# Routed tokens written to their experts' parts of DRAM during the batch attention instead of being gathered by the expert stage

**Trace summary.** One profiled execution on the slowest core, in us unless ns is written; L12 is line 12 of the kernel. 1 busy time (PEld: TensorE's weight loads), 2 busy tenths in 40 slices (PEclk: granted clock), 3 DMA queues, 4 the chain that ended last, 5 costly groups with the idle time before them and its releaser, 6 DMA issues. The chain is left out here.

```text
span 1086.2 us, 24978 instructions
## 1 busy us (share of the span) xinstructions
PE 898.1 (83%) x5505; PEld 643.4 (59%) x5505; DVE 865.1 (80%) x2699; ACT 644.1 (59%) x1629; POOL 766.7 (71%) x643
## 2 busy tenths in 40 slices
PE   3799999999968858889898886388997559999894
PEld 2556666666546635555555554256776458777773
DVE  3589999999968958889898988678566868777775
ACT  1555555554349947676767664388764827656662
POOL 3288888888832249999999997598861027777774
PEclk9899999999989989999999999699999789999997
DMA  8340000000000050000000000633442424333320
GB/s 233 97 131 1 0 0 0 0 0 0 1 4 0 1 154 11 10 19 10 19 10 19 19 11 29 175 89 101 102 101 69 129 77 131 97 98 100 102 84 20
DMA packets 67647, 61.21 MB, mean 56 GB/s; under 512 B 8132, under 2 KB 54672, under 8 KB 67570
## 3 DMA queue, kind: packets, MB, share of 16 engines
q1 hardware_dynamic: 59602, 41.61, 14.0%
q0 software_dynamic: 6816, 18.17, 5.8%
q10 hardware_dynamic: 1152, 0.52, 0.2%
HBM read 30.90 MB, written 21.43 MB: 48 GB/s over the span
## 5 line engine op out<-in xcount | busy, mean ns | idle before, releaser
L464 PE MATMUL a_pS<-a_kv,utri 128*128 128x360 f32 (+3 forms) x768 | 263.1, 479 | 18.6 <-POOL a_kv L455 10.0
L455 POOL TENSOR_TENSOR a_kv<-a_qk,a_vv 128x1152 f32<-128x1152 f32 (+1 forms) x128 | 264.4, 2066 | 13.2 <-DVE a_qk L429 13.2
L464 PEld LDWEIGHTS a_pS<-a_kv,utri 128*128 128x128 f32 x768 | 135.5, 189 | 99.7 <-issue 24.3
L560 POOL TENSOR_TENSOR a_tt<-a_tt 128x576 f32<-128x576 f32 (+1 forms) x128 | 157.1, 1227 | 48.2 <-DVE a_tt L544 43.5
L544 DVE TENSOR_TENSOR a_tt<-a_pS,a_qk 128x360 f32<-128x360 f32 (+3 forms) x384 | 180.7, 525 | 9.6 <-PE a_pS L464 6.6
L1834 POOL DMA_INDIRECT x_yl<-ys,row x71 | 71.2, 1002 | 77.0 <-SPq L1844 55.6
L572 DVE TENSOR_REDUCE a_nd<-a_tt 128x144 f32<-128x720 f32 (+3 forms) x128 | 104.2, 814 | 0.0
L510 ACT ACTIVATE a_tt<-a_pI 128x144 f32<-128x144 f32 (+1 forms) x96 | 40.1, 418 | 105.5 <-PE a_pI L472 105.5
L1840 POOL DMA_INDIRECT out_dram<-x_o,row_z x71 | 73.1, 1029 | 27.7 <-issue 18.7
L503 PEld LDWEIGHTS a_pO<-wgate,a_yT 128*128 128x128 f32 x256 | 44.8, 193 | 75.3 <-issue 45.5
L1780 PE MATMUL x_pZ<-w,x_hT 128*128 x568 | 79.8, 284 | 9.6 <-issue 6.2
(11 more groups left out here) (284 smaller groups left out, 2256.6 us busy)
## 6 DMA issues: line engine op xcount, KB each, us to landing
ys<-gw SPq DMA_DIRECT2D x16, 256.0 KB, 3.7
X<-xs SPq DMA_DIRECT2D x16, 256.0 KB, 5.0
kx<-m_kc SPq DMA_DIRECT2D x64, 64.0 KB, 2.0
ys<-X SPq DMA_DIRECT2D x16, 256.0 KB, 2.5
ax<-m_pc SPq DMA_DIRECT2D x64, 64.0 KB, 2.0
ys<-U SPq DMA_DIRECT2D x16, 256.0 KB
xs<-X SPq DMA_DIRECT2D x15, 256.0 KB, 2.3
w<-in_L_ffn_W_dram SPq DMA_DIRECT2D x1, 2048.0 KB, 12.0
```

Source lines behind the costliest of these rows:

```text
L455: pool.tensor_tensor(kv[:, t % 2, :, :, :], kk.unsqueeze(2).to_broadcast([P, H, J, D]), vv[:, t, :, :].unsqueeze(3).to_broadcast([P, H, J, ...
L464: pe.matmul(pS[c][:, 0:(h1 - h0) * SC], K.utri[:, :], flat[:, h0 * SC:h1 * SC], start=True, stop=True).then_inc(u_done, 1)
L560: pool.tensor_tensor(tt[:, t % 2, :, :, D // 2:D], tt[:, t % 2, :, :, D // 2:D], tt[:, t % 2, :, :, 0:D // 2], ALU.add).then_inc(half_done, 1)
```

**Timings so far.**

| what | value |
| --- | --- |
| median of 3 runs | 1088.47 us |
| the profiled execution's own time, and its span | 1088.03 us, 1086.2 us |
| busy over the span: PE, DVE, ACT, GpSimd | 83%, 80%, 59%, 71% |
| a late step of the batch attention (scores eviction on DVE, 803.40 to 811.33) | 7.93 us |
| GpSimd in each such step: L1198, L1192, L1181, L1186, L1177 | 1.40, 1.30, 1.28, 1.28, 1.27 us |
| its wait for DVE's maximum (L1274) over the 16 steps | 22.9 us |
| the last group's statistics begin on DVE, after which come choice and table | 842.93 us |
| the table's last instruction on DVE (L1671) | 883.36 us |
| first expert product on PE (L1754) | 891.10 us |
| busy from 900 to 1086: PE, DVE, ACT, GpSimd | 157, 139, 106, 134 us of 186 |

**Computes.**

```python
def _L1_ffn_ref(x, Wqkv, bqkv, Wo, bo, g1, be1, g2, be2, Wg, W1, b1, W2, b2):
    def _moe(x, Wg, W1, b1, W2, b2):
        xf = x.reshape(S * B, D)
        logits = xf @ Wg.T
        idx = jnp.argmax(logits, axis=-1)
        out = jnp.zeros_like(xf)
        for e in range(E):
            m = (idx == e)[:, None].astype(xf.dtype)
            h = jax.nn.relu(xf @ W1[e] + b1[e])
            out = out + m * (h @ W2[e] + b2[e])
        return out.reshape(S, B, D)
    y = _layer_norm(x + _mha(x, Wqkv, bqkv, Wo, bo), g1, be1)
    z = _layer_norm(y + _moe(y, Wg, W1, b1, W2, b2), g2, be2)
    return z
...
h = _layernorm(x, axis=-1) * (1 + cb) + sb
x = x + gb * _L1_ffn_ref(h, ...)
```

**Modification.** The position of a token in its expert's list is now computed for two groups at a time inside the attention's steps (`vec_spread`, `vec_rstd`, `vec_choose`, `pe_rank`, `vec_dest`), and GpSimd scatters each tile's rows, with the token's number, its reciprocal deviation and its shift as three more numbers (387 in all), into its expert's part of `ys` (`pool_rows`, four indirect DMAs a group, seven steps behind; seven groups are left for after the loop). The table of token numbers and the gathers go. In the expert stage the sync engine loads a slot's 128 consecutive rows by a plain DMA from an address in a register, ACT normalises them (`act_yn`), and GpSimd has one scatter a slot and one small copy of the places for four slots. GpSimd loses one addition of a bias in each step (`pool_h3`), which is folded into other constants, and subtracts the maximum in place.

```diff
-                    rows = A["ys"][1:1 + B * T, :].rearrange("(g n p) f -> g p n f", p=P, n=4)
-                    for g in range(NT // 4):
-                        sp.dma_start(rows[g][:, :, 2 * P:], K.gw[:, :].unsqueeze(1).to_broadcast([P, 4, P])).then_inc(gw_out, 16)
...
-        def pool_h3(pool, g):
-            pool.wait_ge(h_ready, g + 1)
-            pool.tensor_tensor(K.U[:, ds(4 * g, 4), :], h[:, :, :], over(K.bo[:, :]), ALU.add).then_inc(h3_ready, 1)
+            wait(pool, h_T, g - UG + 1)
+            wait(pool, u_ready, g - UG + 1)
+            pool.tensor_tensor(U[:, held(g), :], xn[:, :, :], over(K.tab[:, 0, :]), ALU.add).then_inc(h_ready, 1)
...
+            pool.tensor_tensor(sm[:, :, :], sm[:, :, :], mx[:, :].unsqueeze(2).to_broadcast([P, 16, 32]),
+                            ALU.subtract).then_inc(s2_ready, 1)
...
+        def vec_spread(v, link, r):
+            mean0, m20, mean1, m21 = (ubn[:, :, i] for i in (1, 2, 4, 5))
+            v.wait_ge(bn_done, 8 * r + 8)
+            wait(v, std_done, r)
+            v.tensor_copy(S[:, pair(r), 3 * P], ids[:, 8 * r:8 * r + 8]).then_inc(rstd_done, 1)
+            link(v.tensor_tensor(udiff[:, :], mean0, mean1, ALU.subtract))
+            link(v.tensor_tensor(uvar[:, :], m20, m21, ALU.add))
+            link(v.scalar_tensor_tensor(out=ustd[:, :], in0=udiff[:, :], scalar=P / 4.0, in1=udiff[:, :],
+                                        op0=ALU.mult, op1=ALU.mult))
+            v.tensor_tensor(uvar[:, :], uvar[:, :], ustd[:, :], ALU.add).then_inc(var_done, 1)
+            link(v.tensor_tensor(udiff[:, :], mean0, mean1, ALU.add))
+        def act_std(act, r):
+            act.wait_ge(var_done, r + 1)
+            act.activation(ustd[:, :], uvar[:, :], ACT.Sqrt, bias=K.eps[:, 0:1], scale=1.0 / P).then_inc(std_done, 1)
+        def vec_rstd(v, link, r):
+            v.wait_ge(std_done, r + 1)
+            v.reciprocal(S[:, pair(r), 3 * P + 1], ustd[:, :]).then_inc(rstd_done, 1)
+            v.wait_ge(rstd_done, 3 * r + 2)
+            v.scalar_tensor_tensor(out=S[:, pair(r), 3 * P + 2], in0=udiff[:, :], scalar=-0.5, in1=S[:, pair(r), 3 * P + 1],
+                                   op0=ALU.mult, op1=ALU.mult).then_inc(rstd_done, 1)
+        def vec_choose(v, link, r):
+            ties = tie[:, :].unsqueeze(1).to_broadcast([P, 8, E])
+            v.wait_ge(l_ps, 2 * r + 2)
+            wait(v, pos_ps, r)
+            link(v.tensor_tensor(lg[:, :, :], pL[:, 0:8 * E].rearrange("p (n e) -> p n e", e=E),
+                                 by_e(S[:, pair(r), 3 * P + 1]), ALU.mult))
+            link(v.tensor_tensor(lg[:, :, :], lg[:, :, :], c8[:, :].unsqueeze(1).to_broadcast([P, 8, E]), ALU.add))
+            link(v.tensor_reduce(best[:, :], lg[:, :, :], AX.X, ALU.max))
+            link(v.tensor_tensor(pick[:, :, :], lg[:, :, :], by_e(best[:, :]), ALU.is_ge))
+            link(v.tensor_tensor(pick[:, :, :], pick[:, :, :], ties, ALU.mult))
+            link(v.tensor_reduce(first[:, :], pick[:, :, :], AX.X, ALU.max))
+            link(v.tensor_tensor(hot[:, :, 1:9].rearrange("p e n -> p n e"), ties, by_e(first[:, :]), ALU.is_equal))
+            v.tensor_tensor_scan(upto[:, :, :].rearrange("p e n -> p (e n)"), reset[:, :, :].rearrange("p e n -> p (e n)"),
+                                 hot[:, :, :].rearrange("p e n -> p (e n)"), 0.0, ALU.mult, ALU.add).then_inc(hot_ready, 1)
+        def pe_rank(pe, r):
+            pe.wait_ge(hot_ready, r + 1)
+            pe.matmul(pos, before[:, :], hot[:, :, 1:9], start=True, stop=False)
+            pe.matmul(pos, ones[:, :], upto[:, :, 0:8], start=False, stop=True).then_inc(pos_ps, 1)
+        def vec_dest(v, link, r):
+            v.wait_ge(pos_ps, r + 1)
+            wait(v, hot_ready, r + 1)
+            v.tensor_tensor(pick[:, :, :], pos.rearrange("p e n -> p n e"), hot[:, :, 1:9].rearrange("p e n -> p n e"), ALU.mult)\
+             .then_inc(pos_read, 1)
+            v.wait_ge(pos_read, r + 1)
+            link(v.tensor_reduce(posf[:, :], pick[:, :, :], AX.X, ALU.add))
+            if r >= 2:
+                for g in (2 * r - 4, 2 * r - 3):
+                    v.wait_ge(rows_out[g % RG], 64 * (g // RG + 1))
+            v.tensor_copy(dest[:, r % 2, :], posf[:, :]).then_inc(dest_ready, 1)
+            if r < G // 2 - 1:
+                link(v.tensor_copy(hot[:, :, 0], upto[:, :, 8]))
+        def pool_rows(pool, g):
+            pool.wait_ge(dest_ready, g // 2 + 1)
+            pool.wait_ge(rstd_done, 3 * (g // 2) + 3)
+            pool.wait_ge(u_ready, g + 1)
+            pool.wait_ge(xb_in[g % RG], 16 * (g // RG + 1))
+            for t in range(4):
+                at = 4 * (g % 2) + t
+                pool.indirect_dma_start(out=A["ys"], out_offset=bass.IndirectOffsetOnAxis(
+                                            ap=dest[:, g // 2 % 2, at:at + 1], axis=0),
+                                        in_=S[:, 4 * (g % RG) + t, :], in_offset=None, bounds_check=E * CAP - 1, oob_is_err=False)\
+                    .then_inc(rows_out[g % RG], 16)
...
+            if s >= 7 and s % 2 == 1:
+                vec_dest(v, link, (s - 7) // 2)
+            if s >= 5 and s % 2 == 1:
+                vec_rstd(v, link, (s - 5) // 2)
+            if s >= 6 and s % 2 == 0:
+                vec_choose(v, link, (s - 6) // 2)
             if there(s - 3):
                 vec_u(v, s - 3)
                 vec_stats(v, s - 3)
+            if s >= 4 and s % 2 == 0:
+                vec_spread(v, link, (s - 4) // 2)
...
         def pool_step(pool, s):
             if there(s + 3):
-                pool_h3(pool, s + 3)
                 pool_xb(pool, s + 3)
             if there(s):
                 pool_shift(pool, s)
             if there(s + 4):
                 pool_h(pool, s + 4)
+            if there(s - 7):
+                pool_rows(pool, s - 7)
...
-                for q in range(8):
-                    n, at = slice(8 * q, 8 * q + 8), 8 * (q % 2)
-                    wait(v, row_ps, q - 1)
-                    v.tensor_tensor(K.X[:, at:at + 8, :], b_of[:, n].unsqueeze(2).to_broadcast([P, 8, P]),
-                                    iota[:, :].unsqueeze(1).to_broadcast([P, 8, P]), ALU.is_equal).then_inc(at_b_done, 1)
...
+                for g in range(G - 7, G):
+                    pool_rows(pool, g)
+                for i in range(RG):
+                    pool.wait_ge(rows_out[i], 64 * ((G - 1 - i) // RG + 1))
...
+        def sp_rows(sp, j):
+            at = sp.value_load(slot_row[0:1, j:j + 1], min_val=0, max_val=E * CAP + P * (SLOTS - NT - 1))
+            wait(sp, yn_ready, j - ROWS + 1)
+            wait(sp, o_ready, j - ROWS + 1)
+            if j >= ROWS:
+                sp.wait_ge(place_ready, (j - ROWS) // 4 + 1)
+            sp.dma_start(yl[:, j % ROWS, :], A["ys"][ds(at, P), :]).then_inc(y_in[j % ROWS], 16)
+        def act_yn(act, j):
+            y_arrived(act, j)
+            wait(act, y_T, j - 3)
+            wait(act, yg_ready, j - 3)
+            r = j % ROWS
+            act.activation(yn[:, j % 4, :], yl[:, r, 0:P], ACT.Identity, bias=yl[:, r, 3 * P + 2:3 * P + 3],
+                           scale=yl[:, r, 3 * P + 1:3 * P + 2]).then_inc(yn_ready, 1)
...
-        def pool_gather(pool, j):
-            wait(pool, o_ready, j - ROWS + 1)
-            wait(pool, y_T, j - ROWS + 1)
-            pool.indirect_dma_start(out=yl[:, j % ROWS, :], out_offset=None, in_=A["ys"],
-                                    in_offset=bass.IndirectOffsetOnAxis(ap=row[:, j:j + 1], axis=0))\
-                .then_inc(y_in[j % ROWS], 16)
+        def pool_places(pool, r):
+            n, at = min(4, SLOTS - 4 * r), 4 * r % ROWS
+            for j in range(4 * r, 4 * r + n):
+                y_arrived(pool, j)
+            pool.tensor_copy(place[:, 4 * r:4 * r + n], yl[:, at:at + n, 3 * P]).then_inc(place_ready, 1)
 
         def pool_scatter(pool, j):
             pool.wait_ge(o_ready, j + 1)
-            pool.indirect_dma_start(out=token_rows, out_offset=bass.IndirectOffsetOnAxis(ap=row_z[:, j:j + 1], axis=0),
+            pool.wait_ge(place_ready, j // 4 + 1)
+            pool.indirect_dma_start(out=token_rows, out_offset=bass.IndirectOffsetOnAxis(ap=place[:, j:j + 1], axis=0),
                                     in_=o[:, j % 4, :], in_offset=None, bounds_check=B * T - 1, oob_is_err=False)\
                 .then_inc(z_out[j % 4], 16)
...
-                for j in range(AHEAD):
-                    pool_gather(pool, j)
+                pool_places(pool, 0)
                 for j in range(SLOTS):
-                    if j + AHEAD < SLOTS:
-                        pool_gather(pool, j + AHEAD)
-                    if j >= 5:
-                        pool_scatter(pool, j - 5)
-                for j in range(SLOTS - 5, SLOTS):
+                    if j % 4 == 0 and j + 4 < SLOTS:
+                        pool_places(pool, j // 4 + 1)
                     pool_scatter(pool, j)
```

More of the change, by code:

```diff
@@ L41 @@
 SLOTS = 71
+CAP = B * T + P
+ROW = 3 * P + 3
```

(114 more changed lines are left out.)

231 lines of the change are left out of this document (80 added, 151 removed).

**After the run.** Run time went up by 6.6%.

The changed kernel takes 1160.9 us (1159.3 to 1163.3 in eight runs) against 1088.7 us of the kernel before; the ratio is 1.0659, with a 95% interval of 1.064 to 1.0678. The profiled execution has a span of 1159.0 us against 1086.2, so 72.8 us are to be found.

What follows compares the result with a forecast made beforehand. The prediction took GpSimd to bound the expert stage. Savings of 21 us on slots, 8 at the end and 4 from an earlier expert start made 33, of which 31 were counted: 1057 us, range 1033 to 1080.

Steps and rivals of the forecast that it cites:

- four with less tensor work, where DVE's added 2.5 us a step bounds, cost 3: Batch attention: four of the nine steps with scatters, bounded by DVE's added work, lengthen the loop by 3 us in all.
- the five full steps: Batch attention steps with scatters and full tensor work: 10.4 us each against 7.9, costing 12 us together.
- The loop was to end 10 us later: Batch attention: costs of 12 and 3 us, less some 5 from the lost addition, delay the loop's end by 10 us.
- 10.4 us of GpSimd's work: Batch attention, a step with scatters: 5.2 us of scatters and 5.25 us of tensor work on GpSimd, against 7.9 before.
- The way to a slower kernel: Scatters stretch all nine attention steps to 13 us, experts stay at 2.4 us by DVE: about 1105 us; slower given 0.10.
- the 1.4 us a step of waiting for the maximum: Batch attention before the change: GpSimd's wait of 1.4 us a step, which the added scatters would overrun.
- 2.1 us a slot: Expert stage: expected pace without gathers on GpSimd, against a mean of 2.4; 21 us saved over 71 slots.
- 29 were forecast: Expert stage: 21 us saved by the faster slots and some 8 us more at the end.
- the 8 us: End of the expert stage: some 8 us saved where GpSimd's scatters lag behind the last products.
- the 2.4 us taken: Expert stage before the change: mean slot time between paces of 1.89 and 2.67 us.
- 28 scatters were put at 36 us: After the attention loop: GpSimd's remaining scatters take 36 us; with 11 more, experts start near 887 us against 891, 4 saved.

**Why the prediction was wrong.**

The forecast was a gain of 31 us (1057 us, 1033 to 1080); the change costs 72 us, and the kernel takes 1160.9 us.

**The main cause is the place of the routing work in DVE's queue.** In the changed kernel's batch attention DVE's addition of the attention's output, which frees the one PSUM bank that PE needs for its next output product, stands behind the new choice of experts, and that waits for logits that PE makes in the same step, or for a square root on ACT. So PE waited 35.2 us for this addition in ten steps, and the steps grew from 7.85 to 13.03 us, 52 of the 73 us. With the addition and its statistics moved ahead of the routing operations, nothing else, that wait went (0.8 us were left) and the kernel took 1135.6 us; with PE's product for the ranks, which waits for DVE's choice, moved one step on as well, it took 1128.8 us. The clock made it worse: the 1008 products of the ten steps kept PE busy for 94.4 us at a granted clock of 0.79, where the kernel before had 75.3 us at 0.98; with both operations moved it was 83.3 us at 0.89. How much of these 52 us is the clock's wasn't separated.

**The step that failed** is the one that counted DVE's new work as a load: "four with less tensor work, where DVE's added 2.5 us a step bounds, cost 3", and nothing for it in the five full steps, put at 12 us by GpSimd's work alone. The work is of about that size (in the ten steps DVE was busy 71.3 instead of 48.1 us), but pieces of it wait for other engines, and what stands behind them in DVE's queue waits too: in one such step the addition began 5.4 us after the softmax's transposition (813.68 to 819.05 us), which it followed at once before. The loop was to end 10 us later; its last subtraction came at 902.2 instead of 828.3 us, and of these 73.9 us 51.8 are the ten steps.

**GpSimd's share was sized rightly.** A step with scatters was put at 10.4 us of GpSimd's work. With scatters alone in the kernel before, at the same load, a full step took 10.25 us and the kernel 1099.5 us, 0.8% more. With the order mended, the ten steps still take 17.9 us more than before; some 10 of them are this load, if it costs the same there, and the rest wasn't separated; the waits left in those steps are DVE's for the square root on ACT (13.1 us) and PE's for DVE's reading of the ranks (9.4 us). The way to a slower kernel that the forecast named, steps of 13 us since GpSimd holds back the subtraction, had the right length and the wrong cause: GpSimd waited 38.3 us in those ten steps for the maximum. One reading beside the 10.4 us was off without harm: the 1.4 us a step of waiting for the maximum is a mean, and 19.2 of the 22.9 us lay in the last three steps of the kernel before; in a full step GpSimd waited 1.3 us for ACT's normalisation instead.

**The expert stage was read rightly, and its gain was lost to the same kind of fault.** GpSimd did set the pace there: before, it waited only 10 us for others in the stage, and without the gathers it waits 102 us. The forecast of 2.1 us a slot came from each engine's work. But the new normalisation stood in ACT's queue behind a relu that waits for PE, and PE's transposition of the slot after next waits for that normalisation: 2.43 us a slot, and 189.9 us for the stage against 195.3. With the normalisation put ahead of the relu the stage took 161.6 us, 2.04 a slot, and the kernel 1131.6 us: a gain of 33.7 us on the stage before, where 29 were forecast. Of those, the 8 us "at the end, where GpSimd's scatters lag behind the last products" were no part of it: the last product began 16.6 us ahead of the end before (1069.65 of 1086.2) and 16.8 after (1142.21 of 1159.0), and 16.8 with the order mended too. The stage before was slower on average than the 2.4 us taken, from 890.9 to 1070.8 us, or 2.53 a slot. So the two errors about cancel, and that 29 is near 33.7 is in part luck.

**A late start was not seen at all**, and cost 19.9 us up to the first subtraction. Waits for the tables and for the gate rows stood ahead of the first step, and seven writes of padding ahead of the first copy of keys in the sync engine's queue. With the waits at their first use the kernel took 1152.8 us, with the padding later too 1147.6. From the first load of the tokens' rows to the first subtraction it took 24.8 us before and 40.3 after, 29.6 with the waits moved and 24.3 with the padding moved too, which is all of it. The other 4.4 us come from ahead of the attention: 2.6 us are the token-shift stage's, which got new products, and the rest is no more than kernels with the same code up to there differ by (2.4 us).

**After the loop** 28 scatters were put at 36 us and the way from them to the experts at 11. From the first to the end of the last they took 41.3 us (910.17 to 951.51), since twice GpSimd waited for DVE's choices (4.35 and 1.65 us), and the first expert product came 17.6 us after that.

The three mendings (both operations of the attention moved, the waits and the padding later, the normalisation ahead of the relu) were run apart, not together. If their gains in the ratio added up (0.031, 0.0133 and 0.0284 of 1.0659), the kernel would stand within 1% of the kernel before, at some 1080 us. That is an estimate.

**What to carry to other kernels.**

Before adding up what an engine has to do in a step, write down for each new operation what it waits for and what stands behind it in its queue. An operation that frees a buffer for another engine (here the emptying of the one PSUM bank) goes ahead of work that waits for that engine's results of the same step; work that is not needed in the same step goes a step later. An engine's wait that grows while its own work shrinks says that it isn't the bound: follow whom it waits for, until two engines wait for each other.

**What the runs showed of the hardware that was not expected.**

A square root between exponentials costs ACT two table loads of 1.28 us in each pair of steps (at 831.04 and 832.65 us in the trace of the changed kernel, behind an activation that ended at 831.02). The Trainium skill's page "ScalarE: Activation LUTs" puts a load at 1283 ns and adds a drain of about 1380 ns to every switch (section "What ACT_TABLE_LOAD costs"); the trace agrees on the load, and shows no such drain: the square root starts 1.29 us after its load began, and the second load 0.32 us after that.

One small DVE operation took four times as long beside a GpSimd addition. In the timeline of the changed kernel the first of these two lines overlaps the third; the second ran while GpSimd issued scatters.

```profile
790.17 1.19 DVE L1384 TENSOR_TENSOR m_pick<-m_pick,m_tie 128x64 f32<-128x64 f32 x1
...
817.93 0.29 DVE L1384 TENSOR_TENSOR m_pick<-m_pick,m_tie 128x64 f32<-128x64 f32 x1
...
790.01 1.26 POOL L1192 TENSOR_TENSOR X<-X,m_gb 128x512 f32<-128x512 f32 x1
```

In the six kernels that choose the experts inside the steps it is the same: this operation took 1.18 to 1.20 us beside GpSimd's addition, the comparison ahead of it 1.05 to 1.07 us beside another addition, and either 0.22 to 0.30 us where GpSimd had scatters or nothing. Each of the 23 long ones ended within 0.1 us of the end of GpSimd's addition.

The Trainium skill's page "GPSIMD Engine Reference" (section "8. Key points") says that GpSimd shares its SBUF interfaces with VectorE, with contention for DVE instructions of two SBUF inputs; the 1.19 against 0.29 us agree.

A plain write of 193.5 KB of padding rows took the sync engine 1.27 us of its queue (8.87 us for seven), as long as GpSimd needs for a scatter of 128 rows with its issue.
